# Column attention in tiles of 8 positions, with weights fetched behind it

**Profiler page.** How to read it: one execution, slowest core, us unless ns; L and a number is a source line. 1 busy time by engine, 2 the same in 40 slices (tenths; PEclk the granted TensorE clock), 3 DMA queues, 4 the chain that set the end, 5 groups by cost and what they waited for, 6 DMA issues and landing times. The chain is left out here.

```text
span 5555.2 us, 80577 instructions
## 1 busy us (share of the span) xinstructions
PE 4634.4 (83%) x24790; PEld 2294.3 (41%) x24790; DVE 3661.0 (66%) x5335; ACT 2924.1 (53%) x4729; POOL 2523.8 (45%) x2287
## 2 busy tenths in 40 slices
PE   5888958878888879989786898888888888888697
PEld 2456732224555522255554333333333333333232
DVE  4665536666676767655543688888888888887433
ACT  1222225546566634411132677777777777777254
POOL 3551000004555511100021688888888888888300
PEclk9888979998999999955566799999999999999799
DMA  1000010000000000000000233333333333333001
GB/s 57 10 11 2 0 27 0 0 4 2 2 2 2 2 1 0 0 0 0 0 0 0 100 130 129 129 137 129 129 129 130 129 129 135 131 129 140 13 0 30
DMA packets 77632, 292.21 MB, mean 53 GB/s; under 512 B 36178, under 2 KB 40350, under 8 KB 44574
## 3 DMA queue, kind: packets, MB, share of 16 engines
q1 hardware_dynamic: 73374, 285.78, 14.2%
q0 software_dynamic: 4096, 4.20, 0.4%
HBM read 283.66 MB, written 6.29 MB: 52 GB/s over the span
## 5 line engine op out<-in xcount | busy, mean ns | idle before, releaser
L2112 POOL TENSOR_TENSOR G_state<-G_state,G_c_wide 128x512 f32<-128x512 f32 x1024 | 1294.2, 1281 | 370.3 <-DVE G_state L2023 362.2
L2023 DVE TENSOR_TENSOR_SCAN G_state<-G_decay_ps,G_drive 128x512 f32<-128x512 f32 x1024 | 1200.1, 1206 | 139.9 <-ACT G_decay_ps L2201 139.6
L2352 PE MATMUL G_y_ps<-G_state,ident 128*128 128x512 f32 x2048 | 1090.0, 639 | 17.7 <-DVE G_mixed L2006 16.8
L2213 ACT COPY G_drive<-G_drive_ps 128x512 f32<-128x512 f32 x1024 | 597.4, 584 | 189.9 <-PE G_drive_ps L2342 107.6
L2352 PEld LDWEIGHTS G_y_ps<-G_state,ident 128*128 128x128 f32 x2048 | 343.9, 194 | 451.4 <-issue 324.1
L2342 PE MATMUL G_drive_ps<-G_diag,G_duT 32*128 32x256 f32 x4096 | 326.3, 437 | 173.6 <-ACT G_drive L2213 170.8
L2201 ACT ACTIVATE G_decay_ps<-G_dt,G_af 128x508 f32<-128x508 f32 x512 | 351.4, 686 | 87.5 <-DVE G_state L2023 85.0
L2201 ACT ACTIVATE G_decay_ps<-G_dt,G_ab 128x508 f32<-128x508 f32 x512 | 354.3, 692 | 71.9 <-DVE G_state L2023 71.9
L2342 PEld LDWEIGHTS G_drive_ps<-G_diag,G_duT 32*128 32x128 f32 x4096 | 202.6, 202 | 387.9 <-ACT G_drive L2213 369.8
L1174 POOL TENSOR_TENSOR C_e<-C_e 128x512 f32<-128x512 f32 x128 | 163.0, 1274 | 304.0 <-ACT C_e L1234 303.4
L817 DVE TENSOR_TENSOR L0m_hid<-L0m_hid,L0m_cw_ps 128x1024 f32<-128x1024 f32 x128 | 156.2, 1220 | 135.6 <-PE L0m_cw_ps L956 107.5
(11 more groups left out here) (439 smaller groups left out, 9394.1 us busy)
## 6 DMA issues: line engine op xcount, KB each, us to landing
G_c_wide<-G_c_rows SPq DMA_DIRECT2D x256, 1024.0 KB, 4.6
h<-in_positions_dram SPq DMA_DIRECT2D x1, 4096.0 KB, 13.0
out_dram<-h SPq DMA_DIRECT2D x1, 4096.0 KB, 20.7
As_rows<-in_L_tok_W_dram,As_ids POOLq DMA_INDIRECT x128
G_c_rows<-G_low SPq DMA_DIRECT2D x64, 32.0 KB, 4.5
L_ffn_w<-in_L_ffn_W_dram SPq DMA_DIRECT2D x6, 256.0 KB
C_alibi<-in_alibi_dram SPq DMA_DIRECT2D x1, 464.0 KB, 3.1
H_w<-in_L_ffn_W_dram SPq DMA_DIRECT2D x2, 128.0 KB
```

The source lines that it names most:

```text
L2023: nc.vector.tensor_tensor_scan(state[:, slot % RING, :], decay_ps[:, slot % 2, :, :].rearrange("p g t -> p (g t)"), drive[:, slot // HALF ...
L2112: nc.gpsimd.tensor_tensor(here, here, c_wide[:, slot // QUAD % 2, slot % QUAD, :], ALU.mult).then_inc(weighted, 1)
L2213: nc.scalar.copy(dst, src).then_inc(drive_copied, 1)
L2352: nc.tensor.matmul(y_ps[:, :], ident[:, :], state[:, slot % RING, :], start=(s == 0), stop=(s == NST - 1)).then_inc(summed, 1)
```

**Old kernel.**

| What | us |
|---|---|
| Time, median of 3 (lowest, highest) | 5554.44 (5547.77, 5556.25) |
| Profiled execution: its own time, its span | 5556.88, 5555.2 |
| First gather issued; last score product ends | 33.4; 458.7 |
| Values: first product to last addition | 471.8 to 736.3 |
| One tile of 4 positions in the values, start to start | 7.9 |
| First VectorE work of the next layer (L711) | 793.2 |
| TensorE busy and clock, 150 to 250 us; 600 to 700 us | 83%, 0.80; 100%, 1.00 |
| VectorE, copy of 128x512 from PSUM | 0.69 |
| ScalarE, copy of 128x512 from PSUM | 0.58 |

**Computes.**

```python
h = W[x] + positions                        # x: 128 sequences x 128 positions, W: 50257 x 64
mn = layernorm(layernorm(h)) * gamma + beta
q, k, v = mn @ Wq, mn @ Wk, mn @ Wv         # 8 heads of 32
g = sigmoid(mn @ Wg + bg)
att = softmax(einsum('slhc,tlhc->sth', q, k) / sqrt(32) / sqrt(128))   # sum over position l too
o = einsum('sth,tlhc->slhc', att, v) * g
h = h + o.reshape(128, 128, 256) @ Wo + bo
# then: mixture of experts (L0), alibi attention and mixture (L1), ...
```

**Patch.** The scores step takes 8 positions at a time (16 tiles) and one layer norm in place of two, with the first one's effect on the variance folded into its constants. Wq and Wk are the stationary operands, so q and k come out turned, two positions at once from the upper and lower 64 rows; the scores are products over 32 rows. `mnT` is kept by ScalarE from PSUM. In the values, `att` times v is made turned by products with 32 columns of v, four heads into the four quarters of the partitions; the gate is made turned as well, GpSimd adds `bo`. Wv, Wg, Wo and the weights of all later layers are put on a list (`pending`) and requested by the SyncE queue inside the scores block and inside the next layer's block; ten requests stay in front of the first gather. The indices are used in place, without a copy and a drain. Removed lines stand above, in the kernel before; the core of what replaces them, indented 8 less:

```diff
...
+        for n in range(WIDE + 1):
+            if n < WIDE:
+                if n >= 2:
+                    pool.wait_ge(embedded, n - 1)
+                for g in range(W):
+                    nc.gpsimd.indirect_dma_start(
+                        out=rows[:, n % 2, g, :], out_offset=None, in_=A["L0_tok_W"][:, :],
+                        in_offset=bass.IndirectOffsetOnAxis(ap=S["A_ids"][:, n * W + g:n * W + g + 1].bitcast(U32), axis=0),
+                    ).then_inc((gathered_even, gathered_odd)[n % 2], 16)
+            if n >= 1:
+                pool.wait_ge(var_ready, n)
+                nc.gpsimd.tensor_tensor(rstd[:, :], var[:, :], S["neg_half"][:, :], ALU.pow).then_inc(rstd_ready, 1)
...
         def embed(n, p):
+            dve.wait_ge((gathered_even, gathered_odd)[p], (n + (2 - p)) * (W * 8))
+            wait_reuse(dve, kept, n)
+            nc.vector.tensor_tensor(x[:, :, :], rows[:, p, :, :], table[:, bass.ds(n * W, W), :], ALU.add).then_inc(embedded, 1)
+            dve.wait_ge(embedded, n + 1)
+            nc.vector.tensor_reduce(total[:, :], x[:, :, :], X, ALU.add).then_inc(total_ready, 1)
+            dve.wait_ge(total_ready, n + 1)
+            nc.vector.scalar_tensor_tensor(out=xc[:, :, :], in0=bc(total[:, :], D), scalar=-1.0 / D, in1=x[:, :, :],
+                                           op0=ALU.mult, op1=ALU.add).then_inc(xc_ready, 1)
...
+        def scaled(n):
+            dve.wait_ge(rstd_ready, n + 1)
+            wait_reuse(dve, turned, n)
+            nc.vector.tensor_tensor(xn[:, :, :], xc[:, :, :], bc(rstd[:, :], D), ALU.mult).then_inc(xn_ready, 1)
+        def empty(k, n, p):
+            dve.wait_ge(filled, 4 * n + k + 1)
+            wait_reuse(dve, scored, (n - 1) * 4)
+            nc.vector.tensor_copy((qT, kT)[k // 2][:, p, k % 2, 1, :, :], ring_ps[:, 1, :, :]).then_inc(emptied_d, 1)
+        def slot(_, n, p):
+            if isinstance(n, int) and n == -1:
+                embed(0, 0)
+                variance(0)
+                scaled(0)
+            if inside(n):
+                empty(0, n, p)
+            if inside(n + 2):
+                embed(n + 2, p)
+            if inside(n):
+                empty(1, n, p)
+            if inside(n + 2):
+                variance(n + 2)
+            if inside(n):
+                empty(2, n, p)
+                empty(3, n, p)
+            if inside(n + 2):
+                scaled(n + 2)
+        sweep_wide(dve, slot, 1)
...
+            nc.scalar.activation(sq[:, :, :], xc[:, :, :], ACT.Square).then_inc(sq_ready, 1)
+            nc.scalar.copy(hs[:, bass.ds(n * W, W), :], x[:, :, :]).then_inc(kept, 1)
...
+            nc.scalar.activation(xT[:, p, :, :], xT_ps[:, :, :], ACT.Identity, bias=S["A_beta"][:, :], scale=S["A_gamma"][:, :])
+            nc.scalar.activation(mnT[:, bass.ds(n * PAIRS, PAIRS), :], xT_ps[:, :, :], ACT.Identity,
+                                 bias=S["A_beta"][:, :], scale=S["A_gamma"][:, :]).then_inc(xT_ready, 1)
...
+        def project(k, n, p):
+            if k == 0:
                 pe.wait_ge(xT_ready, n + 1)
+            wait_reuse(pe, emptied_a, 4 * n + k)
+            wait_reuse(pe, emptied_d, 4 * n + k)
+            w, cols = S["A_w" + "qk"[k // 2]], slice(k % 2 * P, (k % 2 + 1) * P)
+            for r in range(2):
+                half = slice(r * D, (r + 1) * D)
+                ins = nc.tensor.matmul(ring_ps[:, r, :, :], w[half, cols], xT[half, p, :, :], start=True, stop=True)
+            ins.then_inc(filled, 1)
+        def scores(q, n, p):
+            if q == 0:
+                pe.wait_ge(emptied_a, 4 * n + 4)
+                pe.wait_ge(emptied_d, 4 * n + 4)
+            for r in range(2):
+                for u in range(2):
+                    for j in range(4):
+                        head = slice(j * CH, (j + 1) * CH)
+                        ins = nc.tensor.matmul(acc[:, j, u, :], qT[head, p, u, r, q, :], kT[head, p, u, r, q, :],
+                                               start=False, stop=True, skip_group_check=True)
             ins.then_inc(scored, 1)
+        def slot(_, n, p):
+            if isinstance(n, int) and n == -1:
+                turn(0)
+            for k in range(4):
+                if k == 2 and inside(n + 1) and not (isinstance(n, int) and n == -1):
+                    turn(n + 1)
+                if inside(n):
+                    project(k, n, p)
+                if inside(n - 1):
+                    scores(k, n - 1, 1 - p)
+        sweep_wide(pe, slot, 1)
...
+        def gate(u, n, p):
+            dve.wait_ge(g_done, 2 * n + u + 1)
+            for half in range(2):
+                dve.wait_ge(turned, 4 * n + 2 * u + half + 1)
+                if half == 0:
+                    wait_reuse(dve, y_ready, n)
+                here = slice(half * 4, half * 4 + 4)
+                nc.vector.tensor_tensor(ogT[:, u, here, :], oT_ps[:, u, here, :],
+                                        gT[:, p, u, 2 * half:2 * half + 2, :, :].rearrange("p q r s -> p (q r) s"), ALU.mult).then_inc(gated, 1)
+        def output(n):
             dve.wait_ge(y_ready, n + 1)
+            x = hs[:, bass.ds(n * W, W), :]
+            nc.vector.tensor_tensor(x, x, y_ps[:, :, :], ALU.add).then_inc(y_used, 1)
+        def slot(_, n, p):
+            if inside(n + 1):
+                empty(0, n + 1, 1 - p)
+            if inside(n - 1):
+                output(n - 1)
+            if inside(n + 1):
+                empty(1, n + 1, 1 - p)
+            if inside(n):
+                gate(0, n, p)
+                gate(1, n, p)
+        sweep_wide(dve, slot, 1)
...
+        def values(i, n, p):
+            if i == 0:
+                pe.wait_ge(fetched, n + 1)
+                wait_reuse(pe, g_done, 2 * n)
+            else:
+                pe.wait_ge(v_a, 2 * n + 1)
+                pe.wait_ge(v_d, 2 * n + 1)
+            for q in range(2):
+                for r in range(2):
+                    half = slice(r * D, (r + 1) * D)
+                    ins = nc.tensor.matmul(ring_ps[:, r, q * HD:(q + 1) * HD], xs[half, p, 2 * i + q, :], S["A_wv"][half, :],
+                                           start=True, stop=True)
+            ins.then_inc(v_filled, 1)
+        def gates(u, n, p):
+            if u == 0:
+                pe.wait_ge(v_a, 2 * n + 2)
+                pe.wait_ge(v_d, 2 * n + 2)
+            else:
+                pe.wait_ge(g_done, 2 * n + 1)
+            for r in range(2):
+                half = slice(r * D, (r + 1) * D)
+                ins = nc.tensor.matmul(ring_ps[:, r, :], S["A_wg"][half, u * P:(u + 1) * P], xs[half, p, :, :], start=True, stop=True)
+            ins.then_inc(g_filled, 1)
+        def attend(u, n, p):
+            if u == 0:
+                pe.wait_ge(v_a, 2 * n + 2)
+                pe.wait_ge(v_d, 2 * n + 2)
+            for half in range(2):
+                wait_reuse(pe, gated, 4 * n + 2 * u + half - 3)
+                for g in range(half * 4, half * 4 + 4):
+                    for j in range(4):
+                        head = 4 * u + j
+                        ins = nc.tensor.matmul(oT_ps[j * CH:(j + 1) * CH, u, g, :], v[:, p, g // 2, g % 2, head * CH:(head + 1) * CH],
+                                               attT[:, head, :], start=True, stop=True)
+                ins.then_inc(turned, 1)
+        def output(n):
+            pe.wait_ge(gated, 4 * n + 4)
             wait_reuse(pe, y_used, n)
+            for g in range(W):
                 for u in range(2):
+                    ins = nc.tensor.matmul(y_ps[:, g, :], ogT[:, u, g, :], S["A_wo"][:, u, :], start=(u == 0), stop=(u == 1))
             ins.then_inc(y_ready, 1)
+        def slot(_, n, p):
+            if inside(n):
+                attend(0, n, p)
+            if inside(n + 1):
+                values(0, n + 1, 1 - p)
+                values(1, n + 1, 1 - p)
+            if inside(n - 1):
+                output(n - 1)
+            if inside(n + 1):
+                gates(0, n + 1, 1 - p)
+            if inside(n):
+                attend(1, n, p)
+            if inside(n + 1):
+                gates(1, n + 1, 1 - p)
+        sweep_wide(pe, slot, 1)
...
+    @block.sync
+    def _(sp):
+        issue_loads(sp, S["pending"])
...
+    def load(dst, src, later=False):
+(held if hold or later else loads).append((dst, src))
...
+    S["pending"] += [(dst, src, held_loaded) for dst, src in held]
...
+S = {"ctx": ctx, "pending": []}
+first, values_loaded = load_weights(nc, S, A, ["first", "A"])
+_, early = load_weights(nc, S, A, ["L0", "C", "L1"], hold=True)
 await_loads(nc, first)
+column_attention(nc, S, A, values_loaded)
+S["pending"] = []
+_, later = load_weights(nc, S, A, ["G", "H"], hold=True)
 with ExitStack() as inner:
     S["ctx"] = inner
+    _, late = load_weights(nc, S, A, ["E", "F"], hold=True)
     await_loads(nc, early)
     moe_layer(nc, S, "L0m", "L0", False)
+    S["pending"] = []
     alibi_attention(nc, S, A)
     moe_layer(nc, S, "L1m", "L1", True)
```

(142 more changed lines are left out.)

240 lines of the change are left out of this document (80 added, 160 removed).

**Effect.**

| Kernel | Time, us: median (lowest to highest), runs |
|---|---|
| Before | 5551.48 (5547.77 to 5556.25), 4 |
| After | 5229.07 (5222.49 to 5230.55), 4 |

A forecast was written before the change was run, and what follows sets the result against it. GpSimd was to bind the scores and TensorE with waits the values; gains of 22 (start), 209 (scores), 35 (values) and 38 us (loads) sum to 304 us, so 5250 us, range 5212 to 5288.

The forecast's parts named there:

- forecast 209: Scores, 33 to 459 us: 426 us become about 217, 209 gained.
- a serial ring of two layer norms: Scores before: each tile of 4 waits through two layer norms, turns and copies in series, 13.2 us.
- GpSimd's eight gathers and one power: Scores after: GpSimd binds with gathers at 1.25 us each and a power of 1.64 us, 12.2 us with waits.
- about 20 us for the last tile: End of the scores after: added to 195 us for 16 tiles, making about 217 us.
- forecast 22 + 38: Start: first gather near 11 us instead of 33.4, 22 gained; loads behind the values move into the next layer, 38 gained.
- forecast 35: Values, 469 to 736 us: 232 us instead of 267, from 13.9 us a tile by 16, plus 10.
- 11.2 us of TensorE work: Values after, tile of 8: attention products 3.5 us, projections 3.9 us, output products 3.8 us.
- 2.7 us of waits: Values after, each tile: TensorE waits for VectorE's copy behind the first half of the values and behind its output addition.
- the 267 of the sum: Values before: stage length of 469 to 736 us, TensorE-bound at 7.9 us a tile of 4.
- the granted clock as open: Uncertainty: clock of 0.80 to 0.90 in the scores before could stretch the TensorE shares.
- All behind it stays: Everything after column attention, which ends 793 us into the kernel: claimed unchanged, so only four stretches are summed.
- The way to slower: Scores and values: 32-row and 32-column products don't overlap, 13 us more a tile, kernel about 5630 us; slower 0.02.

**Why the prediction was right, and where it was not.**

The forecast was 5250 us; the kernel took 5229 (5551 before). The direction and the larger part of the sum stand on the mechanisms that it named. Two of its steps failed, in opposite directions, and that they nearly offset each other is luck.

**Main cause: the scores, 201 us of 322 (forecast 209).** The stage went from 425.0 to 223.6 us. The forecast said that a serial ring of two layer norms bound it before, and GpSimd's eight gathers and one power after, 12.2 us for 8 positions. Both hold. Three steps from the kernel before to the new one split the gain: with only the gathers of the next tile issued ahead of the power, the stage took 386.4 us (38.6 gained). With one norm besides, 301.4 us (85.0 gained), and TensorE was then 95% busy at full clock, 8.42 us for 4 positions. The last 77.8 us come with the wider tiles, in which both engines do less for 8 positions: TensorE 9.3 us in place of 16.0, as q and k come out turned, and GpSimd 12.1 in place of 15.4. No run gives the share of each. GpSimd binds now: 12.12 us from power to power, filled by 8 gathers and the power. The order is part of it: with the power put ahead of the gathers in the new kernel the stage took 308.0 us, since a landing and a norm then lie in GpSimd's cycle. The 8 us by which the forecast was too high lie mostly in the stage's end: behind 16 cycles of 12.2 us it had about 20 us for the last tile, and there were 28.

**Start and requests, 64 us (forecast 22 + 38).** The first gather went from 33.4 to 9.9 us, and the stretch between the values and the next layer from 57.4 to 16.9 us. With the requests alone put back where they had stood, the new kernel took 5297.4 us, 68 more, at just these two places (25.9 and 41.1), and the scores and values didn't change. The mixture in which the late ones are issued now is 1.7 us longer than before, but it is so with them taken out of it as well.

**Values, 16 us (forecast 35): the term was mis-sized.** It said 11.2 us of TensorE work and 2.7 us of waits for a tile of 8. The waits are right: 0.98 behind the first half of v and 1.6 behind the output. The work is 11.9 us, as the turned products take 3.8 us in place of 3.5 and the projections 4.3 in place of 3.9. What was left out is the clock: after the 1.6 us wait it is at its lower level in about every other tile, where 64 records of products take 3.22 us in place of 1.95. Tiles alternate between 14.4 and 16.1 us, 15.2 on average in place of 13.9; over the 13 tiles of the steady part that is 17 us of the 19 that are missing (the stage before was also 264 us and not the 267 of the sum). With VectorE's copy of the second half of v put ahead of its addition of the output, the wait and the slow tiles are gone together: 12.8 us in every steady tile, the stage 216.2 us, the kernel 5195.2 us. The forecast had named the granted clock as open, and then carried it at full speed in the sum. The granted clock was 0.93 on average from 350 to 450 us. The Trainium skill, "TensorE: Matmul & The Clock Gate", Part 1, says that the throttle, while only one or two cores of a die are busy, has two levels, 1.2 and 2.4 GHz, with the throttled one as the default that activity lifts. The trace agrees: 0.93 is the mean over tiles with records at the one and the other length.

**"All behind it stays": this step failed, by 52 us.** Two unchanged layers became shorter, the alibi attention by 18.7 and the routed layer by 31.1 us, and in both it is TensorE's clock: 0.95 to 0.98 and 0.64 to 0.79 on average, with the same records (7676 and 640) busy for 16.1 and 40.3 us less. In the routed layer TensorE then waited 9.2 us longer for GpSimd's copies (58.0 us in all, 48.8 before), which leaves the 31. At the first tile where the clocks differ for long, the clock fell before behind a TensorE wait of 2.95 us and stayed up after behind one of 2.61, as GpSimd started its second copy 0.75 and not 1.09 us behind the first. That this wait is the cause is not shown: the clock's rise in the layer was already 0.1 us apart, and kernels whose second copies start 0.75 us behind the first in every steady tile had the layer at 240, 245, 253 and 261 us.

Much of these 31 us can be had without the change: 34 or 10 memsets on GpSimd put into the kernel before, behind column attention, shortened the routed layer to 244.9 and 253.1 us, and the kernel by 21 and 23 us; with the gathers ahead and one norm, in tiles of 4, it took 261.1. That the layer's clock turns on shifts this small is shown; what it is in the shift stays open, and so does why all five kernels with the new column attention reach 240. For the alibi attention's 19 us no run found the trigger: the memsets left it at 723.7 and 717.7 us, and every kernel with the new column attention had 704 to 707. The Trainium skill, "TensorE: Matmul & The Clock Gate", section "HAM oscillation — how this bites in real kernels", tells of a loop that waits in every tile and so starts each of them throttled. The trace of the routed layer agrees in part: products of 1.03 us took 1.54 behind such a wait, but not every tile there is slowed.

**Why the sum was close all the same.** Up to the next layer the forecast was 304 us and the profile shows 282.5; later layers added 52 that it had left out. Without those the kernel would have stood near 5270 to 5280 us, an estimate from these figures, inside the range of 5212 to 5288 but near its end.

**The way to slower did not occur.** The forecast's strongest way to slower was that the products of 32 rows and 32 columns don't overlap, and cost near 17 us for 64; they take 3.8 us in the values and 4.4 in the scores, as the same forms of the alibi attention had shown.

**What to carry to other kernels.**

Find the ring that binds a stage, then ask what binds once it is gone: here the second norm (85 us), then TensorE at 95% with GpSimd 0.7 us a tile behind it, so that both had to be lightened (78 us), then GpSimd's 1.25 us for each gather. In a stage that TensorE binds, order the other engines' queues so that the copy it waits for comes ahead of an addition that nobody needs yet, since a wait can cost clock besides (here 0.8 us a tile on top of 1.6). And when unchanged layers move, compare their granted clock and busy time on equal records before crediting the change; a shift of the old kernel by a few memsets on an idle engine shows how much it can gain without the change.

**What the runs showed of the hardware.**

- A gather of 128 rows of 64 floats holds GpSimd for 0.94 us, with 0.30 us of issue behind it, and lands 2.5 us from its issue; the one behind a power took up to 1.44 us.
- A layer in which TensorE waits 1.5 to 1.8 us a tile on average for GpSimd's copies ran, with the same code, at a granted clock of 0.63 or 0.83 in like stretches, 271 or 240 us long, and with other shifts 245, 253 and 261 us long. Ten memsets on GpSimd 2000 us ahead of it were enough for 18 us of this.
- GpSimd's second of two equal copies started 0.74 us behind the first, or 0.74 and 0.82 us in turn, with the same code at that place. That alone did not set the layer's length.
- In the values, behind a wait of 1.6 us, about every other tile had its next products at the lower level (3.22 for 1.95 us). With that wait gone and one of 0.98 us left, all steady tiles ran at full speed.
